# The preparation copies of the first attention's front on POOL in place of ACT

### What does this kernel compute?

```python
def _L0_conv_ref(x, qkv_w, qkv_b, proj_w, ...):
    xn = _layer_norm(x, norm1_w, norm1_b)
    xp = jnp.pad(xn, ((0, 0), (0, pad_h), (0, pad_w), (0, 0)))
    ...
    qkv = win.reshape(Bn, N, D) @ qkv_w + qkv_b
    q, k, v = (qkv[0], qkv[1], qkv[2])
    attn = jnp.einsum('bqc,bkc->bqk', q * scale, k)
    Rh = rel_pos_h[coords]
    Rw = rel_pos_w[coords]
    rel_h = jnp.einsum('bhwc,hkc->bhwk', r_q, Rh)
    rel_w = jnp.einsum('bhwc,wkc->bhwk', r_q, Rw)
    attn = (attn.reshape(-1, WS, WS, WS, WS) + rel_h[:, :, :, :, None] + rel_w[:, :, :, None, :]).reshape(-1, N, N)
    attn = jax.nn.softmax(attn, axis=-1)
    out = jnp.einsum('bqk,bkc->bqc', attn, v)
    ...
    x = shortcut + out
    xn2 = _layer_norm(x, norm2_w, norm2_b)
    h = jax.nn.gelu(xn2 @ fc1_w + fc1_b, approximate=False)
    x = x + (h @ fc2_w + fc2_b)
    return x
...
x = _L0_conv_ref(x, ...)
x = _L1_conv_ref(x, ...)     # the same steps, 12 heads of 48, one window of 16x16
return x
```

### What was edited?

POOL makes the column table, V's high weights, the two parts of `hot` that attention 0 uses, and the pads of `KR0`; ACT made them before. ACT keeps the row table, the high weights of queries and keys and `hot`'s part for attention 1. POOL does the column table behind the normalisation's root, then V's high and low weights and `hot`, all ahead of its gathers of the remaining rows; the pads come between the gathers of the normalised rows and those of the queries. The semaphore of `hot` becomes three, the tables' two.

```diff
@@ -185,13 +185,15 @@
         eps_group = sem("eps_group")
         table0_zeroed = sem("table0_zeroed")
         table0_done = sem("table0_done")
-        hot_done = sem("hot_done")
+        table0w_done = sem("table0w_done")
+        hot_done = {n: sem(f"hot_{n}_done") for n in ("main", "rem", "l1")}
         kpad_done = sem("kpad_done")
         pads_done = sem("pads_done")
         zeros_done = sem("zeros_done")
         gathers_zeroed = sem("gathers_zeroed")
         w0_scaled = sem("w0_scaled")
         w0_high_done = sem("w0_high_done")
+        w0v_high_done = sem("w0v_high_done")
         w0_low_done = sem("w0_low_done")
         w0v_low_done = sem("w0v_low_done")
         table1_zeroed = sem("table1_zeroed")
@@ -608,7 +610,7 @@
                 def positions(i):
                     if i == 0:
                         pe.wait_ge(self.q_done, PAIRS)
-                        pe.wait_ge(self.table_done, 4)
+                        self.pe_tables(pe)
                     if i % 2:
                         pe.wait_ge(self.k_out, (i + 1) // 2)
                     dst = self.rel_bank(i)
@@ -658,8 +660,6 @@
 
             def act_front(self, act):
                 for step, i in self.FRONT:
-                    if (step, i) == ("r", 0):
-                        self.act_pads(act)
                     (self.act_k if step == "k" else self.act_rel)(act, i)
 
             def dve_front(self, dve):
@@ -692,7 +692,7 @@
                 self.q_part, self.q_done, self.k_part, self.k_out = (sem("a0_" + k) for k in
                                                                      ("q_part", "q_done", "k_part", "k_out"))
                 self.xgath, self.gath = sem("a0_xgather"), sem("a0_gather")
-                self.window, self.tables, self.table_done, self.rel_order = WS, rel0_table, table0_done, "l g n"
+                self.window, self.tables, self.rel_order = WS, rel0_table, "l g n"
                 self.rel_low_part, self.rel_tile = rel0_part, rel0
 
             def q_lines(self, line):
@@ -738,7 +738,7 @@
                 if h == 0:
                     pe.wait_ge(self.gath, 10)
                     pe.wait_ge(pads_done, 1)
-                    pe.wait_ge(hot_done, 2)
+                    pe.wait_ge(hot_done["rem"], 1)
                 for j in range(2):
                     nc.tensor.matmul(dst[j][:, 0, :], QR0[:, h + j, :], KR0[:, h + j, :], start=True, stop=False)
                     nc.tensor.matmul(dst[j][:, 0, :], relR0[:, h + j, :], hot[:, HOT["rem"]], start=False, stop=False)
@@ -799,6 +799,10 @@
                 if self.units[u][0] == "main":
                     return probs[u % PROBS][0:QT, :, 0:NMAIN], rsum[0:QT, u, :].unsqueeze(2)
                 return probs[u % PROBS][:].rearrange("p t c -> p (t c)")[:, N0:NKR], rsum[:, u, 0:1]
+
+            def pe_tables(self, pe):
+                pe.wait_ge(table0_done, 2)
+                pe.wait_ge(table0w_done, 2)
 
             def pe_weights(self, pe):
                 pe.wait_ge(w0_low_done, 1)
@@ -850,10 +854,6 @@
                     mm = nc.tensor.matmul(self.V_BANKS[2][0:NREM, 0:C], xr[:, xp, :], w, start=(i == 0), stop=(i == 4))
                 mm.then_inc(self.v, 1)
 
-            def act_pads(self, act):
-                act.wait_ge(kpad_done, 3)
-                nc.scalar.copy(KR0[:, :, 0:N0], kpad[:].unsqueeze(2).broadcast_to([P, PAIRS, N0]).bitcast(F32)).then_inc(pads_done, 1)
-
             def dve_late_v(self, dve):
                 dve.wait_ge(zeros_done, 2)
                 places = (V0[:, 0, :, 0:D0], QT), (V0[:, 1, :, 0:D0], QT), (VR0[:, :, 0:D0], NREM)
@@ -880,6 +880,8 @@
                             while len(head.shape) < len(s.shape):
                                 head = head.unsqueeze(1)
                             nc.gpsimd.tensor_tensor(d, s.bitcast(F32), head.broadcast_to(list(s.shape)), ALU.mult).then_inc(self.gath, 1)
+                pool.wait_ge(kpad_done, 3)
+                nc.gpsimd.tensor_copy(KR0[:, :, 0:N0], kpad[:].unsqueeze(2).broadcast_to([P, PAIRS, N0]).bitcast(F32)).then_inc(pads_done, 1)
                 pool.wait_ge(self.q_done, PAIRS)
                 by_heads(QR0, Q0, "q_head")
                 between()
@@ -899,11 +901,8 @@
                 self.ahead, self.project_after = 3, 2
                 self.q_out, self.q_done, self.q_low = (sem(n) for n in ("a1_q_out", "a1_q_done", "a1_q_low"))
                 self.k_high, self.k_out = sem("a1_k_high"), sem("a1_k_out")
-                self.window, self.tables, self.table_done, self.rel_order = H, rel1_table, table1_done, "l n g"
+                self.window, self.tables, self.rel_order = H, rel1_table, "l n g"
                 self.rel_low_part, self.rel_tile = rel1_part, rel1
-
-            def act_pads(self, act):
-                pass
 
             def q_lines(self, line):
 
@@ -935,7 +934,7 @@
                             rows = slice(HALF * j, HALF * (j + 1))
                             nc.tensor.matmul(dst[j][:, t, :], left[rows, g, q], right[rows, g, :], start=(t + i == 0), stop=False)
                 if g == 0:
-                    pe.wait_ge(hot_done, 3)
+                    pe.wait_ge(hot_done["l1"], 1)
                     pe.wait_ge(self.rel_mix, 2 * RELS)
                 for j in range(2):
                     at = HOT["l1"].start + T * j
@@ -972,6 +971,9 @@
 
             def probs_and_scale(self, u):
                 return probs[u % PROBS][:], rsum[:, u, :].unsqueeze(2)
+
+            def pe_tables(self, pe):
+                pe.wait_ge(table1_done, 4)
 
             def pe_weights(self, pe):
                 pe.wait_ge(w1_low_done["q"], 1)
@@ -1090,8 +1092,20 @@
             pool.wait_ge(prep_pool, 1)
             a0.norm.pool_rstd(pool)
 
-            pool.wait_ge(w0_high_done, 5)
+            pool.wait_ge(ld["pack"], 16)
+            pool.wait_ge(table0_zeroed, 2)
+            pool.wait_ge(a0.norm.rstd, 1)
+            for j in range(2):
+                nc.gpsimd.tensor_copy(*windows(rel0_table[1], "tab0w", j, 2 * D0, WS)).then_inc(table0w_done, 1)
+            pool.wait_ge(table0w_done, 2)
+            pool.wait_ge(ld["wv0"], 16)
+            nc.gpsimd.tensor_copy(w0v_high[:], wqkv0[:, 2]).then_inc(w0v_high_done, 1)
+            pool.wait_ge(w0v_high_done, 1)
             nc.gpsimd.tensor_tensor(w0v_low[:], wqkv0[:, 2], w0v_high[:].bitcast(F32), ALU.subtract).then_inc(w0v_low_done, 1)
+
+            pool.wait_ge(ld["hot"], 16)
+            for name, cols in (("main", HOT["main"]), ("rem", slice(HOT["rem"].start, HOT["flags"].stop))):
+                nc.gpsimd.tensor_copy(hot[:, cols], hot_whole[:, cols]).then_inc(hot_done[name], 1)
 
             def high_part(l, c):
                 pool.wait_ge(ld[f"fc1_{l}"], 16)
@@ -1134,7 +1148,7 @@
             pe.wait_ge(ld["pack"], 16)
             a0.pe_front(pe)
             pe.wait_ge(ld["l0"], 16)
-            pe.wait_ge(hot_done, 1)
+            pe.wait_ge(hot_done["main"], 1)
             a0.pe_run(pe)
             m0.pe(pe)
             a1.pe_front(pe)
@@ -1160,20 +1174,11 @@
             a0.norm.act_high(act)
             act.wait_ge(w0_scaled, 1)
             first_high(1, "wk0")
-            act.wait_ge(ld["wv0"], 16)
-            nc.scalar.copy(w0v_high[:], wqkv0[:, 2]).then_inc(w0_high_done, 1)
-            tables(rel0_table[1:2], ("tab0w",), 2 * D0, WS, 1, table0_done)
-            act.wait_ge(ld["hot"], 16)
-
-            def hot_copy(cols):
-                nc.scalar.copy(hot[:, cols], hot_whole[:, cols]).then_inc(hot_done, 1)
-            hot_copy(HOT["main"])
             a0.act_front_q(act)
-            hot_copy(slice(HOT["rem"].start, HOT["flags"].stop))
             a0.act_front(act)
             a0.act_run(act)
-            hot_copy(HOT["l1"])
-
+            act.wait_ge(ld["hot"], 16)
+            nc.scalar.copy(hot[:, HOT["l1"]], hot_whole[:, HOT["l1"]]).then_inc(hot_done["l1"], 1)
             act.wait_ge(ld["wk1"], 16)
             nc.scalar.activation(wk1_high[:], wk1[:], ACT.Copy, scale=float(D1 ** -0.5)).then_inc(w1_high_done["k"], 1)
             act.wait_ge(ld["wq1"], 16)
```

### What did one profiled run look like?

How to read it: one execution, slowest core, us unless ns; L and a number is a source line. 1 busy time by engine, 2 the same in 40 slices (tenths; PEclk the granted TensorE clock), 3 DMA queues, 4 the chain that set the end, 5 groups by cost and what they waited for, 6 DMA issues and landing times.

```text
span 120.8 us, 2459 instructions; the slowest of 8 cores (118.8 to 120.8 us)
## 1 busy us (share of the span) xinstructions
PE 103.0 (85%) x885; PEld 86.7 (72%) x885; DVE 82.0 (68%) x207; ACT 78.3 (65%) x202; POOL 65.3 (54%) x88
## 2 busy tenths in 40 slices
PE   0026999968787989799999999959999999999991
PEld 0016989857565867587997988859869777696990
DVE  5629784789678767578959296999677674667002
ACT  3447999995978588737990397989587481004800
POOL 8300639937958457136997079965676464024000
DMA  3999996998600000000000000000000000000001
GB/s 98 155 309 310 328 343 110 282 342 200 256 0 0 5 0 0 5 0 3 0 0 0 5 0 3 0 5 0 0 3 5 0 0 0 0 0 5 0 0 65
DMA packets 3020, 8.57 MB, mean 71 GB/s; under 512 B 320, under 2 KB 1600, under 8 KB 3008
## 3 DMA queue, kind: packets, MB, share of 16 engines
q1 hardware_dynamic: 3008, 8.42, 23.7%
HBM read 8.22 MB, written 0.20 MB: 70 GB/s over the span
## 4 chain that ended last, share of the span: by engine, by line
PE 57%; ACT 19%; DVE 9%; DMA 5%; POOL 3%; issue 3%; SPq 1%; DVEq 0%; ACTq 0%
PE bank L364 10%; ACT rel_part L646 8%; PE bank L396 6%; PE bank L275 6%; DMA wqkv<-in_wqkv 5%; PE bank L965 5%; PE bank L523 5%; PE bank L950 5%; PE bank L761 4%; PE bank L936 4%; PE bank L943 3%; PE bank L283 3%; ACT Q1W L991 2%; ACT QK_part L819 2%; PE bank L778 2%
## 5 line engine op out<-in xcount | busy, mean ns | idle before, releaser
L508 POOL TENSOR_TENSOR probs<-probs,rsum 112x448 f32<-112x448 f32 (+2 forms) x30 | 25.0, 846 | 13.5 <-DVE rsum L971 7.9
L467 ACT ACTIVATE probs<-bank,nmax 112x224 f32<-112x224 f32 (+1 forms) x48 | 21.6, 469 | 4.3 <-DVE nmax L454 4.3
L454 DVE TENSOR_REDUCE nmax<-bank 112x2 f32<-112x448 f32 (+2 forms) x30 | 17.5, 599 | 2.7 <-PE bank L943 2.5
L653 DVE TENSOR_TENSOR rel<-bank,rel_part 64x384 fp32r<-64x384 f32 x16 | 8.9, 556 | 4.0 <-ACT rel_part L646 3.6
L290 ACT CAST xnH<-bank 128x256 fp32r<-128x256 f32 x6 | 2.2, 374 | 13.3 <-PE bank L283 13.2
L646 ACT ACTIVATE rel_part<-bank,pack 64x384 fp32r<-64x384 f32 x16 | 10.0, 626 | 0.9 <-PE bank L621 0.6
L467 ACT ACTIVATION_READ_ACCUMULATOR probs<-bank,nmax 112x1 f32 (+1 forms) x48 | 10.2, 213 | 0.0
L488 ACT COPY PT<-bank 112x448 f32<-112x448 f32 (+1 forms) x10 | 5.6, 557 | 7.1 <-PE bank L950 4.3
L231 POOL TENSOR_TENSOR lnrs<-lnag,mhalf 128x1 f32<-128x1 f32 x6 | 3.5, 590 | 11.7 <-DVE lnag L226 11.6
L283 PE MATMUL bank<-pack,xhat 128*128 128x128 f32 x16 | 4.5, 357 | 5.8 <-DVE xhat L313 5.8
L488 DVE COPY PT<-bank 128x512 f32<-128x512 f32 (+1 forms) x14 | 9.0, 651 | 0.3 <-PE bank L761 0.2
(11 more groups left out here) (172 smaller groups left out, 325.2 us busy)
## 6 DMA issues: line engine op xcount, KB each, us to landing
fc<-in_fc SPq DMA_DIRECT2D x2, 768.0 KB, 14.5
fc<-in_fc SPq DMA_DIRECT2D x2, 576.0 KB, 19.5
wk<-in_wk SPq DMA_DIRECT2D x1, 768.0 KB, 11.3
wq<-in_wq SPq DMA_DIRECT2D x1, 768.0 KB, 12.9
hot_whole<-in_hot SPq DMA_DIRECT2D x1, 672.0 KB, 7.2
wqkv<-in_wqkv SPq DMA_DIRECT2D x3, 192.0 KB, 6.1
wv<-in_wv SPq DMA_DIRECT2D x1, 576.0 KB, 14.2
wo<-in_wo SPq DMA_DIRECT2D x1, 576.0 KB, 20.1
```

Source lines behind the costliest of these rows:

```text
L454: nc.vector.tensor_reduce(nmax[0:view.shape[0], u % RING, 0:view.shape[1]], view, AX.X, ALU.max, negate=True)\
L467: nc.scalar.activation(probs[u % PROBS][0:rows, t, 0:cols], view[:, t, :], ACT.Exp, bias=nmax[0:rows, u % RING, t:t + 1], accum_out=esum[0 ...
L508: nc.gpsimd.tensor_tensor(view, view, scale.broadcast_to(list(view.shape)), ALU.mult).then_inc(self.scaled, 1)
L653: nc.vector.tensor_tensor(dst, src, part, ALU.subtract).then_inc(self.rel_mix, 1)
```

### How long did it take before?

| | us |
|---|---|
| median of 3 executions (121.35 to 121.92) | 121.43 |
| profiled execution | 122.61 |
| its span on the slowest core (others 118.8 to 119.6) | 120.8 |
| busy: PE, DVE, ACT, POOL | 103.0, 82.0, 78.3, 65.3 |
| chain that ended last: PE, ACT, DVE, DMA, POOL | 57%, 19%, 9%, 5%, 3% |

### What happened to the run time?

The edit cost 1.2% of the run time.

The change makes the kernel slower: 123.33 us (median of 4 executions, 122.65 to 123.82) against 121.64 us for the kernel before on the same chip, a ratio of 1.0116 with a 95% interval of 1.0076 to 1.0156. The ratios in this document leave out three slower executions: one of 123.39 us with only the table and the pads on POOL, one of 131.29 us with one filling product, and one of 131.12 us of the kernel before beside it.

The account below looks back on a forecast made before the run. With ACT freed, TensorE was taken to bind: its first position block ends at 17.65 + 1.35 = 19.0 us, so ACT begins there and not at 19.96; 121.43 - 0.95, about 120.5 us, between 119.7 and 121.4.

Parts of the forecast that it names:

- The step that failed: Query and key products in the first front: TensorE works without a gap, so the first position block ends at about 19.0 us.
- the 7.75 us for which POOL sat idle: POOL's gap ahead of w0v_low, claimed to take most of the moved copies' roughly 4 us.
- The slower case that it named: POOL's copies at half speed beside DVE push gathers past the keys' end; first scaled probabilities 0.8 us later, 122.2 us; slower 0.08.
- the forecast 4: POOL in the first front: the moved copies should cost it about 4 us, most of it in the first gap.
- in place of 0.95: End of ACT's rel_parts, last keys and first scores: about 0.95 us earlier, with attention passing the shift on.
- the forecast had 1.35: TensorE's position products ahead of ACT's first rel_part: 1.35 us for each of four blocks.

### Why was the prediction wrong?

- **The cause of the outcome.** POOL's new copies of V's weights and of `hot`, at 8 to 12 us of the span, slow the VectorE operations up to `xnL`, the low part of the normalised image, which TensorE needs for its second pass over the query products: on the slowest core one of 0.35 us takes 0.84, and one of 0.42 takes 0.72 to 0.77 on all cores. In the kernel before TensorE came to that pass only 0.2 us after `xnL` was ready (12.70 against 12.50), so it now pauses for 0.8 to 1.5 us, and behind the pause most cores go on at the slow product rate of 0.213 us until 16.3 to 18.5 us, where the kernel before reached 0.12 us a product by 14.5. With nothing changed but that those copies wait for `xnL`, the kernel took 121.14 us, 0.9944 of before, where the change as made is at 1.0116.
- **The step that failed.** The prediction let TensorE work without a gap through the query and key products, at the pace of the kernel before, and so be ready for the positions at 17.65 us and end their first block at 19.0. On the slowest core it paused 0.93 us, stayed at the slow rate until 18.1 and not 14.2 us, and began the positions at 19.35; ACT's first `rel_part` started at 20.91, not at 19.0. The forecast of 120.5 us became 123.33.
- **What was read the wrong way round.** The prediction did see that POOL and VectorE slow each other: POOL's subtraction of V's weights took 2.11 us beside VectorE, and one of the same shape 0.98 elsewhere. It charged this to POOL, which has time, by the 7.75 us for which POOL sat idle. But in these rows the one that pays is the one that starts second. In the kernel before POOL came second, and its subtraction took 2.11 us; started first in the changed kernel it took 1.00. With the copies put ahead into POOL's idle time POOL came first, and VectorE, which had 0.2 us to spare, paid.
- **The slower case that it named** was POOL's queue, with its gathers behind the end of the keys. That did not happen: POOL waited 2.01 us for the queries and 3.44 us for the last keys, longer than before (1.86 and 2.96), although its busy time grew by 5.2 us (65.3 to 70.5) and not by the forecast 4.
- **What held.** ACT freed of its copies does wait for TensorE (0.89 us ahead of the first `rel_part`), the eight `rel_part`s keep their length (5.54 against 5.57 us), and what the front loses reaches the end: span less last key is 92.6 to 92.8 us on every core of the changed kernel, 92.7 to 92.8 in the kernel before. With the pause taken away by that one wait the gain is there, though smaller than forecast: 0.56%, about 0.7 us, in place of 0.95. The first block of positions there took 1.57 us up to ACT's first `rel_part`, where the forecast had 1.35; and ACT's start, counted from the first query product, moved forward by 0.4 to 1.6 us, least on the core that reached 0.12 us a product last, which was also the slowest. With only the table and the pads on POOL, and V's weights and `hot` left on ACT, it is as large (0.9944), so the other copies bought nothing that can be measured.
- **How the two parts of the loss were told apart.** Filling TensorE's pause with one product that nothing reads, with `xnL` nearly as late, brought the kernel from 1.0116 to 1.0027 (0.9986 to 1.0068) of before. Of the distance from 1.0116 to 0.9944 about half (0.9%) is thus the slow rate and about half (0.8%) the lateness, each uncertain by about 0.5%. A second, opposite run agrees: the kernel before, with three additions that nothing reads ahead of `xnL` on VectorE and no copy moved, paused 1.5 us on every core, kept the slow rate to 16.2 us or later on seven of eight, and took 1.0223 of before.

### What carries over to other kernels?

Before work is moved to an idle engine, list what runs beside it at that moment on the engine that it slows, as POOL and VectorE slowed each other here, and how much slack that one has: here 0.2 us of slack between VectorE's `xnL` and TensorE outweighed 7.75 us of idle time on POOL. A short wait of TensorE early in a kernel is not priced by its length: look at the spacing of equal products on both sides of it, and on all cores. Where such copies must move, hold them behind the operations on the path; one wait did it here.

### What did the runs show of the hardware that was not expected?

- The granted clock of TensorE reads 1.00 in the windows of both stretches, with products at 0.213 us (1.2 GHz, 256 columns) and at 0.12 us (2.1 columns a nanosecond, the 2.4 GHz level): in this profile the step shows only in the spacing of equal products. The windows of the changed kernel's slowest core, one in the slow stretch and one in the fast, with the granted clock third from the right:

```profile
13.00:18.00 5.00, 5.00 (x24) 5.00 (x25) 4.20 (x8) 3.40 (x6) 3.33 (x7) 1.00 1.00 323
18.40:19.20 0.80, 0.80 (x9) 0.80 (x7) 0.36 (x1) 0.74 (x2) 0.80 (x2) 1.00 0.83 291
```
  The Trainium skill (TensorE: Matmul & The Clock Gate, Part 1) says that the array's clock is gated to half or full rate by how busy the engine has been; the two spacings, a factor of 1.8 apart, agree roughly.
- The same pause did not cost every core the same. Cores 6 and 7 of the changed kernel paused 0.91 and 0.93 us; one reached 0.12 us a product 0.3 us behind the pause, the other 5.2 us behind it, and their spans are 118.8 and 121.7 us. Since the slowest core sets the time, the kernel paid the unlucky case each time: in all four executions the slowest core had a span of 120.9 to 122.0 us. What decides it on a core was not tried.
- The slowing of VectorE and POOL goes both ways. VectorE's scaling of the key weights went from 0.35 to 0.84 us on the slowest core, where POOL was first. POOL's cast of V's high weights took 0.50 us on four cores of the changed kernel, 0.97 on the slowest, where it started at 8.23 us inside a VectorE subtraction (7.88 to 8.84), and 1.94 us where, with the added wait, it started inside the first of two such subtractions of 1.82 us together: it ended 0.36 us behind the second.
